# A table for the turns of the last stages, halves of the last chunk, and the first field sums copied by ScalarE

### What does this kernel compute?

```python
e = stack([tbl_f[ids[:, f]] for f in range(32)], axis=1)      # 512 x 32 x 32
def L0(inputs, W0, W1):                                       # inputs = x = e
    x, res = inputs, []
    for W in (W0, W1):
        z = einsum('bhd,bmd->bhmd', inputs, x).reshape(b, n * x.shape[1], k)
        x = einsum('bpd,pj->bjd', z, W)                       # j = 128
        res.append(x)
    return sum(concatenate(res, axis=1), axis=-1)             # 512 x 256
h = concatenate([L0(e, W0, W1), dense_ctx], axis=1)           # 512 x 272
h = maximum(h @ W_top1 + b_top1, 0)                           # 512 x 512
h = maximum(h @ W_top2 + b_top2, 0)                           # 512 x 256
y = h @ W_top3
```

### What does the change do?

TensorE's and ScalarE's order for chunks 3 to 15 comes from a table: for each chunk the parts to add, the sums to take and the tower step. The last tile's four chunks are summed one by one. Chunk 15 is prepared in two halves of four gathers each, the second with a semaphore of its own. From chunk 7 on (`LATE`) the sums of chunk c-1 are copied before chunk c is prepared. `form_chunk` now forms wide, far, near, each behind its own wait, and the far products come before the near ones. The wide bank is laid out anew, so that groups of four samples alternate between the two partition halves. For chunks 0 and 1 ScalarE copies the fields' sums.

```diff
-NP = NC // 2
+NP = (T - 1) * CT // 2
+NA = NP + CT
+        TURNS = {                       # chunk: (parts to add, sums (n, step), tower (tile, step))
+            3: (None, [(0, 0)], None),
+            4: (None, [(0, 1)], None),
+            5: (0, [(1, 0)], None),
+            6: (None, [(1, 1)], None),
+            7: (1, [(2, 0)], (0, 0)),
+            8: (None, [(2, 1)], (0, 1)),
+            9: (2, [(3, 0), (3, 1)], (0, 2)),
+            10: (3, [(4, 0)], (1, 0)),
+            11: (None, [(4, 1)], (1, 1)),
+            12: (4, [(5, 0), (5, 1)], (1, 2)),
+            13: (5, [(6, 0), (6, 1)], (2, 0)),
+            14: (6, [(7, 0), (7, 1)], (2, 1)),
+            15: (7, [(8, 0), (8, 1)], (2, 2)),
+        }
+        LATE = 7
+        FIELDS_BY_ACT = 2
+        def parts_of(c):
+            if c < NC - 1:
+                return [(c, 0, GC)]
+            return [(c, 0, QUAD), (c + 1, QUAD, GC)]
...
             # VectorE, form_products(c, n, first, end): the far products first
+                last.then_inc(far_products_ready, 1)
+                for s in range(1, F4):
...
+            def prepare(c):
+                for n, first, end in parts_of(c):
+                    turn_rows(c, first, end)
+                    form_products(c, n, first, end)
             def save_far(c):
...
+                if c < FIELDS_BY_ACT:
+                    return
...
-            for c in range(3, NC - 1):
-                turn_rows(c)
-                form_products(c)
-                save_far(c - 1)
-            save_far(NC - 2)
-            turn_rows(NC - 1)
-            form_products(NC - 1)
+            for c in range(3, NC):
+                if c >= LATE:
+                    save_far(c - 1)
+                prepare(c)
+                if c < LATE:
+                    save_far(c - 1)
             save_far(NC - 1)
...
             # ScalarE
+            for c in range(CT - 1, NC):
+                _, sums, tower = TURNS[c]
+                if c >= LATE:
+                    save_near(c - 1)
+                    if tower[1] == 0:
+                        save_x(tower[0])
                 for _ in form_blocks(c):
                     pass
+                if c < LATE:
+                    save_near(c - 1)
+                if tower and tower[1]:
+                    tower_step(tower[1], tower[0])
+                for n, step in sums:
+                    if step:
+                        save_parts(n)
+                if tower and not tower[1]:
+                    tower_step(0, tower[0])
...
             # TensorE, form_chunk(c), for each part of the chunk
+                    pe.wait_ge(blocks_ready, part + 1)      # then wide
+                    pe.wait_ge(far_products_ready, part + 1)    # then far
+                    pe.wait_ge(products_ready, part + 1)    # then near
...
-            for c in range(CT - 1, NC - 1):
-                n, half = divmod(c - CT + 1, 2)
-                t, step = divmod(c - 2 * CT + 1, CT)
-                if half == 0 and n:
-                    add_parts(n - 1)
-                sum_chunks(n, (half,))
-                if t >= 0 and step < 3:
-                    tower_step(step, t)
-                form_chunk(c)
-            add_parts(NP - 3)
-            sum_chunks(NP - 2)
-            tower_step(0, T - 2)
-            add_parts(NP - 2)
-            tower_step(1, T - 2)
-            sum_chunks(NP - 1)
-            form_chunk(NC - 1)
-            add_parts(NP - 1)
-            tower_step(2, T - 2)
-            sum_chunks(NP)
-            add_parts(NP)
+            for c in range(CT - 1, NC):
+                add, sums, tower = TURNS[c]
+                if add is not None:
+                    add_parts(add)
+                if tower and tower[1]:
+                    tower_step(tower[1], tower[0])
+                for n, step in sums:
+                    sum_chunks(n, (step,))
+                if tower and not tower[1]:
+                    tower_step(0, tower[0])
+                form_chunk(c)
+            add_parts(NA - 2)
+            sum_chunks(NA - 1)
             pe.wait_ge(y_saved, T - 1)
             for m in range(M1):
                 mm(last_h1[m], top1_ctx[:, m * P:(m + 1) * P], dense_t[:, T - 1, :],
                    start=m % (M1 // 2) == 0, stop=False, skip_group_check=True)
+            add_parts(NA - 1)
             pe.wait_ge(x_saved, T)
```

More of the change, by code:

```diff
@@ L136, in build, with side_of @@
         far_bank = psum[:, 2, :].rearrange("p (x h) -> p h x", h=HALF)
-        wide_bank = psum[:, 3, :].rearrange("p (x r f) -> p r f x", r=F // F4, f=F4)
+        wide_bank = psum[:, 3, :].rearrange("p (n q r f) -> p r f n q", q=Q, r=F // F4, f=F4)
+        def side_of(sums, side):
+            return sums.rearrange("p f (n s q) -> p s f n q", s=QPC, q=Q)[:, side]
         ps_parts = psum[:, 4, 0:2 * J].rearrange("p (k j) -> p k j", k=2)
@@ L185, in build @@
         blocks_ready = sem("blocks_ready")
+        far_products_ready = sem("far_products_ready")
         products_ready = sem("products_ready")
+        gathered_last = sem("gathered_last")
         w0_turned = sem("w0_turned")
@@ L284, in _ @@
                                             bass.IndirectOffsetOnAxis(idx[:, g:g + 1], 0)
-                                            ).then_inc(gathered[c % CT], 16)
+                                            ).then_inc(gathered_last if c == NC - 1 and j >= QUAD
+                                                       else gathered[c % CT], 16)
         @block.vector
@@ L400, in add_moved, with turn_rows @@
                 nc.vector.tensor_tensor(v, v, psum[:, v_bank(NEAR_AT + k), :], ALU.add).then_inc(v_added, 1)
-            def turn_rows(c):
-                dve.wait_ge(gathered[c % CT], (c // CT + 1) * GC * 16)
-                if c >= SLOTS:
+            def turn_rows(c, first, end):
+                if end < GC:
+                    dve.wait_ge(gathered[c % CT], (c // CT * GC + end) * 16)
+                elif first:
+                    dve.wait_ge(gathered_last, (end - first) * 16)
+                else:
+                    dve.wait_ge(gathered[c % CT], (c // CT + 1) * GC * 16)
+                if c >= SLOTS and not first:
                     dve.wait_ge(products_ready, c - SLOTS + 1)
@@ L408, in turn_rows, with form_products @@
                     dve.wait_ge(near_formed, c - SLOTS + 1)
[L409 to L423, removed]
+                own = rows[:, c % CT, first * D:end * D]
+                nc.vector.transpose(stems[:, c % SLOTS, first:end, 0:F], own).then_inc(stems_ready, 1)
+                nc.vector.transpose(turned[c % SLOTS][:, first * F:end * F], own).then_inc(rows_turned, 1)
+            def form_products(c, n, first, end):
+                dve.wait_ge(rows_turned, n + 1)
+                dve.wait_ge(stems_ready, n + 1)
+                own = pairs[:, c % SLOTS, first:end, :]
+                by_quarter = turned[c % SLOTS][:, first * F:end * F].rearrange("p (g u f) -> p g u f", u=4, f=F4)
+                fields = stems[:, c % SLOTS, first:end, 0:F].rearrange("p g (u f) -> p g u f", u=4)
+                shape = [P, end - first, F4, F4]
                 for half in range(2):
@@ L429, in form_products @@
                         fields[:, :, 2 * half + 1, :].unsqueeze(2).to_broadcast(shape), ALU.mult)
+                last.then_inc(far_products_ready, 1)
+                for s in range(1, F4):
+                    m, start = F4 - s, near_row(s, 0, 0)
+                    last = nc.vector.tensor_tensor(own[:, :, start:start + 4 * m].rearrange("p g (u i) -> p g u i", u=4),
+                                                   by_quarter[:, :, :, 0:m], fields[:, :, :, s:F4], ALU.mult)
                 last.then_inc(products_ready, 1)
+            def prepare(c):
+                for n, first, end in parts_of(c):
+                    turn_rows(c, first, end)
+                    form_products(c, n, first, end)
             def save_far(c):
@@ L441, in save_far @@
                         last = nc.vector.tensor_copy(
-                            chunk_of(field_t, c)[k * F:(k + 1) * F, :, side * X // 2:(side + 1) * X // 2],
-                            wide_bank[side * SIDE:side * SIDE + F, k, :, :])
+                            side_of(chunk_of(field_t, c), side)[k * F:(k + 1) * F],
+                            wide_bank[side * SIDE:side * SIDE + F, k])
                 last.then_inc(fields_saved, 1)
-            turn_rows(0)
-            form_products(0)
+            prepare(0)
             dve.wait_ge(near_cleared, 1)
@@ L453, in _ @@
             form_moved_near_squares().then_inc(moved_near_ready, 1)
-            turn_rows(1)
-            form_products(1)
+            prepare(1)
             dve.wait_ge(left_saved, F // 2 * 3 // 4)
@@ L464, in _ @@
             save_far(0)
-            turn_rows(2)
-            form_products(2)
+            prepare(2)
             save_far(1)
@@ L481, in form_blocks @@
             def form_blocks(c):
```

(94 more changed lines are left out.)

### Where does the old version spend its time?

One profiled execution on the slowest core, in us unless ns is written; L12 is line 12 of the kernel. 1 busy time (PEld: TensorE's weight loads), 2 busy tenths in 40 slices (PEclk: granted clock), 3 DMA queues, 4 the chain that ended last, 5 costly groups with the idle time before them and its releaser, 6 DMA issues.

```text
span 206.3 us, 7723 instructions
## 1 busy us (share of the span) xinstructions
PE 185.4 (90%) x3306; PEld 158.6 (77%) x3306; DVE 133.7 (65%) x445; ACT 116.3 (56%) x320; POOL 128.8 (62%) x150
## 2 busy tenths in 40 slices
PE   1899999975699999998899994799999969999995
PEld 1555554555589999997899993799999959989984
DVE  6610999999999998929392908593819589102300
ACT  2236787882917787829292907482829366034522
POOL 3777878787777777777777777777777771000000
PEclk9999999996969999999699999679999999999979
DMA  5998000100111101001111100111111000000000
GB/s 136 290 233 217 15 10 13 16 7 14 17 15 18 16 16 16 16 16 17 15 18 18 16 16 13 16 17 15 16 16 18 16 16 11 0 3 3 3 3 0
DMA packets 12486, 6.93 MB, mean 34 GB/s; under 512 B 3346, under 2 KB 12178, under 8 KB 12452
## 3 DMA queue, kind: packets, MB, share of 16 engines
q1 hardware_dynamic: 8356, 4.33, 8.9%
q0 software_dynamic: 4096, 2.11, 6.9%
HBM read 6.43 MB, written 0.00 MB: 31 GB/s over the span
## 4 chain that ended last, share of the span: by engine, by line
POOL 57%; issue 19%; PE 16%; DVE 4%; DMA 1%; ACT 1%; POOLq 1%
POOL rows L283 57%; PE psum L622 16%; DMA rows<-in_rows,idx 1%; DVE left_space L441 1%; DVE pairs L421 1%; POOLq L57 1%; DVE pairs L426 1%; DVE blocks L293 0%; ACT left_space L534 0%; DVE left_space L437 0%; DVE dense_t L294 0%; DVE start_row L291 0%; DVE stems L409 0%; ACT left_space L524 0%; ACT left_space L614 0%
## 5 line engine op out<-in xcount | busy, mean ns | idle before, releaser
L283 POOL DMA_INDIRECT rows<-in_rows,idx x128 | 127.7, 997 | 41.4 <-issue 38.7
L622 PE MATMUL psum<-blocks,pairs 64*64 64x64 f32 (+1 forms) x1536 | 39.0, 229 | 5.6 <-DVE w_space L437 5.0
L622 PEld LDWEIGHTS psum<-blocks,pairs 64*64 64x64 f32 (+1 forms) x1536 | 35.0, 142 | 11.3 <-issue 11.0
L409 DVE STREAM_TRANSPOSE stems<-rows 128x256 f32<-128x256 f32 x16 | 7.1, 445 | 39.0 <-DMA rows<-in_rows,idx 38.9
L497 ACT COPY blocks<-stems 32x256 f32<-32x256 f32 x64 | 25.6, 399 | 0.6
L622 PE MATMUL psum<-w_rest,w_sb 128*128 128x400 f32 x64 | 24.4, 547 | 1.0 <-DVE w_rest L310 1.0
L421 DVE TENSOR_TENSOR pairs<-psum,stems 128x224 f32<-128x224 f32 (+6 forms) x112 | 23.8, 283 | 0.5
L622 PE MATMUL psum<-left_space,top 128*128 128x128 f32 (+1 forms) x144 | 21.4, 307 | 2.0 <-ACT left_space L528 1.5
L488 ACT ACTIVATE stems<-stems 128x128 f32<-128x128 f32 x16 | 5.0, 310 | 31.8 <-DVE stems L409 25.9
L622 PEld LDWEIGHTS psum<-w_rest,w_sb 128*128 128x128 f32 x64 | 13.3, 209 | 12.0 <-issue 3.4
L622 PEld LDWEIGHTS psum<-left_space,top 128*128 128x128 f32 (+1 forms) x144 | 18.4, 205 | 3.9 <-ACT left_space L528 1.7
(11 more groups left out here) (81 smaller groups left out, 227.9 us busy)
## 6 DMA issues: line engine op xcount, KB each, us to landing
w_sb<-in_L_rec_W SPq DMA_DIRECT2D x4, 512.0 KB, 7.0
rows<-in_rows,idx POOLq DMA_INDIRECT x128, 2.4
top<-in_W_top SPq DMA_DIRECT2D x2, 512.0 KB
w_space<-in_L_rec_W SPq DMA_DIRECT2D x2, 256.0 KB, 3.7
w_sb<-in_L_rec_W SPq DMA_DIRECT2D x4, 128.0 KB, 5.8
ids_sb<-in_ids SPq DMA_DIRECT2D x1, 64.0 KB, 1.8
dense<-in_dense_ctx SPq DMA_DIRECT2D x1, 32.0 KB, 3.5
top_ctx<-in_W_top SPq DMA_DIRECT2D x1, 32.0 KB
```

The lines of the kernel that those rows point to most:

```text
L283: pool.indirect_dma_start(rows[:, c % CT, j * D:(j + 1) * D], None, table, bass.IndirectOffsetOnAxis(idx[:, g:g + 1], 0)).then_inc(gathere ...
L409: nc.vector.transpose(stems[:, c % SLOTS, :, 0:F], rows[:, c % CT, :]).then_inc(stems_ready, 1)
L622: return nc.tensor.matmul(*args, **kw)
```

### How long did it take before?

| | |
|---|---|
| median of 3 runs | 208.01 us |
| the profiled execution's own time | 208.1 us |
| its span | 206.3 us |
| TensorE busy | 185.4 us (90%) |
| VectorE busy | 133.7 us (65%) |
| ScalarE busy | 116.3 us (56%) |
| GpSimd busy | 128.8 us (62%) |
| gathers | 128, mean busy 997 ns, median 2.4 us from issue to landing |
| granted TensorE clock, mean | 0.95 |
| copies of the fields' sums, 32x128, VectorE | 128 in two groups, 284 and 283 ns each |
| copies of the squares' sums, 32x128, ScalarE | 128 in two groups, 258 ns each |

### Did it help?

Change in run time: -5.8%.

| | before | after |
|---|---|---|
| median, 10 runs each | 207.92 us | 195.33 us |
| ratio, 95% interval | | 0.9415 (0.9371 to 0.9459) |
| span of the profiled execution | 206.3 us | 193.2 us |
| granted TensorE clock, mean | 0.95 | 0.991 |
| TensorE busy | 185.4 us | 176.1 us |

The account below looks back on a forecast made before the run. The prediction took TensorE, slower than the gather supply at the end and stopped about 9 us before, as the bound. 208.0 less 5 (stops), 4 (clock) and 1 (start), plus 1 (new waits), gives 199 us, range 194.5 to 204.

Parts of the forecast that it names:

- 1 us of new waits: Behind the forming of chunk 15, whose own sums must still be copied, added and sent through the tower: 1 us added.
- TensorE no longer stops for gathers: Chunks 9 to 15: TensorE reaches them after their rows have arrived, counting the turns with full-clock durations.
- moving work forward adds little to TensorE's work: Near sums: a pair took 3.66 us, one chunk 1.93 us, so two single chunks cost what the pair did.
- the copies had to come ahead of the preparation: From chunk 7: sums copied before the next chunk is prepared; VectorE's far-sum copy behind it had cost 3.0 us at longest.
- The start: Chunks 0 and 1: ScalarE relieves VectorE of eight 0.28 us copies for each, about 1 us saved.
- The stops: Between 60 and 206 us: TensorE stood still about 9 us, of which about 5 us would be taken back.
- The low clock: After the longest stop: granted clock 0.66 for 10 us, worth 3.4 us; about 4 us of lost clock taken back.
- The rival that was feared: Nine turns from chunk 7: waits over 1 us more each, clock falling, 213 us; slower by over 1% given 0.06.

### Why was the prediction right, and where its sizes were off?

The prediction was 199 us (194.5 to 204), reached as 208 less 5 us of stops, 4 us of low clock and 1 us at the start, plus 1 us of new waits. Measured were 195.33 us: the direction and the mechanism hold, the gain was 12.6 us where 9 had been forecast. 2.8 us of the gain, as the two profiles show it, are a low clock that no part of the change is shown to remove; without them the sum of the terms would have been off by about 1 us.

**The main cause** of the gain is that TensorE no longer stops for gathers: 4.5 us less of stops and 4.4 us less of low clock behind them, 8.9 of the 12.9 us that the two timelines account for. GpSimd's gathers begin 1.25 us apart, so that a chunk's eight take 10 us, in both kernels. When the kernel before was given half of the gathers from chunk 4 on, and nothing else was changed (its sums are then of other samples, its work is the same), it took 192.6 us (ratio 0.930), and had no stop of TensorE between 61 and 167 us. The change reaches nearly the same, 195.3 us, with all gathers, by giving TensorE work of earlier chunks for the time in which rows are late. The Trainium skill (DMA: Bandwidth & Descriptors, Issuing engine by pattern) lists indirect transfers under GpSimd alone; in these traces all gathers are GpSimd's, and no run tried another engine.

**That moving work forward adds little to TensorE's work** held. The near sums of two single chunks took 2 x 1.93 us against 3.66 for a pair; one more fold cost 0.6 us, which the prediction left out, and the halves of the last chunk 0.3 us.

**That the copies had to come ahead of the preparation** was right as a mechanism, though the prediction made it one item in a list and did not say how much hung on it. With the old order of copies and the new table the kernel took 203.1 us (ratio 0.974): VectorE stood 4.7 us for the rows of chunk 10 with the far sums of chunk 9 uncopied, and TensorE 3.4 us for those. With the old turns and the early copies it took 204.5 us (ratio 0.988), with 8.8 us of waits for blocks. The parts don't add up: taking away the early copies costs 3.3% of the time before, taking away the table 4.6%, and ScalarE's field copies 1.6%, 9.5% together, where the whole gain is 5.9%. Table and early copies each bring most of what they bring only with the other. Preparing the last chunk in halves brought nothing: without it the kernel took 194.3 us (ratio 0.938). The new order within a chunk (wide, far, near) and the new layout of the wide bank were never put back alone, so what they bring is not shown; forming a chunk without a stop takes 3.05 us in both kernels.

**The start** was forecast at 1 us, and 3.2 us were measured at the first pair sum: 2.1 us by which the work ahead of it began earlier, and 1.15 us of clock. The prediction counted what the spared copies release directly, and missed that VectorE's 2.4 us hold up ScalarE, which holds up TensorE. The 1.15 us are 28 transposes that took 5.10 us before, at a granted clock of 0.57 from 58 to 62 us, and 3.95 us after; with half of the gathers the kernel before took 3.96 us for them, with the same VectorE copies in front. With VectorE's field copies put back the changed kernel took 198.8 us (ratio 0.958), and chunk 15 was formed 2.2 us later; another 1.6 us of that profile are a low clock in the last tower. In the kernel before, the same step alone gave nothing: 206.6 us, ratio 0.999. There the 3.4 us won at the start went into later stops, one of which grew from 0.6 to 2.7 us.

**The stops** were forecast at 5 us less out of 9, and 1 us new. Added up, the stops before came to 8.1 us, not 9, and they went to 3.7 us behind the first 62 us, so 4.5 us net instead of 4: the new stops (0.8 and 0.8 us for blocks, 0.4 and 0.9 us for field sums) took the place of some that I had counted as staying.

**The low clock** was forecast at 4 us. Behind the stops that are gone it came to 4.4 us. The prediction had read 3.4 of its 4 us from a granted clock of 0.66 over 10 us; the matmuls there took 2.8 us longer than at full clock, and 1.6 us more lay around 100 us, behind a stop of 1.5 us. In all some 7 us of it are gone, but the 1.15 us in the transposes and 1.6 us in the last tower, whose 32 matmuls took 5.47 us in the profile before and 3.84 us after, the change is not shown to have earned. The kernel before with half of the gathers, and the kernel before with ScalarE's field copies, also took 3.84 us for that tower, and the changed kernel with VectorE's field copies took 5.46 us.

**The rival that was feared**, new waits of over 1 us in each of nine turns, 213 us, did not come: after chunk 7 TensorE's only stops up to the end of chunk 15 are 0.43 us, for field sums of chunk 12, and none over 1 us.

### What carries over to other kernels?

Where one queue delivers at a fixed pace and an in-order engine both prepares the newest delivery and clears away the last result, put the clearing first, and lay out the consumer's turns so that it always has older work; with one of the two left out 1 to 3% were gained here, with both 6%. Time won ahead of a paced supply showed up here only once the stops behind it were gone (nothing in the kernel before, 2.2 us of 3.25 in the changed one), so a change that measured zero may be worth trying again after another has taken the stops away. To learn whether a supply is the brake, give the kernel less of it and leave the rest alone.

### What did the runs show of the hardware that had not been expected?

The granted clock did not follow the length of the last stop alone. In the changed kernel with the old turns 16 matmuls took 1.98 instead of 1.09 us after a stop of 3.26 us, and in the one with the copies behind the preparation 1.97 us after one of 2.41 us; but in the kernel with the old turns a stop of 2.03 us before chunk 13 left them at 1.09 us, and in the kernel before a stop of 1.48 us was followed by 16 matmuls in 3.22 instead of 2.05 us. The last tower comes behind the same work in both of these profiles, with one stop of 0.51 us before the fold and none between that and it, and yet ran at two speeds; first the kernel before, then the kernel before with half of the gathers:

```profile
196.45 0.63 PE L622 MATMUL psum<-fold,left_space 128*128 128x32 f32 x4 [0.51 <-ACT left_space L524]
197.01 1.15 PE L622 MATMUL psum<-dense_t,top_ctx 17*128 17x128 f32 x8
198.09 5.47 PE L622 MATMUL psum<-left_space,top 128*128 128x128 f32 x32
```

```profile
182.36 0.63 PE L622 MATMUL psum<-fold,left_space 128*128 128x32 f32 x4 [0.51 <-ACT left_space L524]
182.92 1.15 PE L622 MATMUL psum<-dense_t,top_ctx 17*128 17x128 f32 x8
184.00 3.84 PE L622 MATMUL psum<-left_space,top 128*128 128x128 f32 x32
```

A single profile can so be 1.6 us off in this place, and 1.15 us in the 28 transposes at 57 us. The stretch from 189 to 192 us of the changed kernel with VectorE's field copies, which lies in its last tower (5.46 us), was granted 0.53 on average, close to the lower of the clock's two levels, 1.2 against 2.4 GHz. That a long enough pause makes the clock fall to the lower level, and that the work behind it starts slow, is what the Trainium skill says (TensorE: Matmul & The Clock Gate, HAM oscillation — how this bites in real kernels); the stops of 3.26 and 2.41 us here agree, the stop of 2.03 us left the matmuls at full speed, and in the last tower the clock fell with no stop of any such size before it. What decides between the two levels there, no run shows.
